# Value projections one block later in the first stage of an attention and feed-forward layer

**Trace summary.** The page is one execution under the profiler, slowest core; times in us unless marked ns, Lnnn a source line. Parts: engine busy times, 40 slices in busy tenths (PEclk is TensorE's granted clock), DMA queues, the critical chain, the costliest instruction groups (busy, mean ns, idle before and its releaser), DMA issues.

```text
span 2345.1 us, 24009 instructions; the slowest of 8 cores (2334.2 to 2345.1 us)
## 1 busy us (share of the span) xinstructions
PE 2058.0 (88%) x9424; PEld 907.3 (39%) x9424; DVE 444.5 (19%) x592; ACT 950.3 (41%) x947; POOL 67.1 (3%) x87
## 2 busy tenths in 40 slices
PE   0766699888777986999999999999999999999971
PEld 0333244222222343444444444444444444444441
DVE  1111100443323343000111100111000110011134
ACT  4332344777666243333332333332333323333324
POOL 1100000410000000000000000000000000000000
PEclk9887799999999998999999999999999999999995
DMA  6311045621000233444553444553444534445525
GB/s 190 135 54 54 27 157 169 184 68 47 1 1 2 89 108 125 151 155 155 160 188 101 154 158 144 179 180 101 151 145 159 189 118 144 152 154 164 185 81 216
DMA packets 75566, 298.66 MB, mean 127 GB/s; under 512 B 8512, under 2 KB 8640, under 8 KB 69056
## 3 DMA queue, kind: packets, MB, share of 16 engines
q1 hardware_dynamic: 70848, 263.58, 34.8%
q0 software_dynamic: 4608, 33.56, 4.2%
HBM read 280.33 MB, written 16.78 MB: 127 GB/s over the span
## 4 chain that ended last, share of the span: by engine, by line
PE 78%; ACT 12%; issue 5%; DVE 3%; DMA 2%; ACTq 0%; DVEq 0%; SPq 0%; POOL 0%; POOLq 0%
PE ps_b L668 19%; PE ps_a L676 19%; PE ps_a L709 9%; PE ps_b L709 9%; ACT pt L451 6%; PE ps_a L402 3%; PE ps_a L442 3%; PE ps_a L584 3%; PE ps_a L323 2%; PE ps_a L308 2%; PE ps_b L584 2%; PE ps_b L402 1%; PE ps_b L323 1%; DMA wst<-wk_pe 1%; ACT h1t L358 1%
## 5 line engine op out<-in xcount | busy, mean ns | idle before, releaser
L249 ACT CAST wbf<-wst 128x1024 bf16<-128x1024 f32 x384 | 393.9, 1044 | 497.9 <-DMA wst<-wgu_pe 256.9
L668 PE MATMUL ps_b<-h2f,wbf 128*128 128x512 bf16 x2048 | 454.7, 380 | 4.0 <-ACT wbf L249 4.0
L676 PE MATMUL ps_a<-h2f,wbf 128*128 128x512 bf16 x2048 | 452.5, 379 | 0.0
L668 PEld LDWEIGHTS ps_b<-h2f,wbf 128*128 128x128 bf16 x2048 | 200.9, 98 | 247.4 <-issue 7.3
L676 PEld LDWEIGHTS ps_a<-h2f,wbf 128*128 128x128 bf16 x2048 | 200.4, 98 | 241.7
L688 DVE TENSOR_TENSOR a_sb<-silu_t,ps_a 128x1024 bf16<-128x1024 f32 x64 | 78.2, 1222 | 817.6 <-PE ps_a L676 679.1
L709 PE MATMUL ps_a<-a_sb,wbf 128*128 128x512 bf16 x1024 | 226.2, 379 | 5.9 <-DVE a_sb L688 5.9
L451 ACT ACTIVATE pt<-ps_a 128x2048 bf16<-128x2048 f32 x112 | 189.2, 1689 | 99.1 <-PE ps_a L442 99.1
L709 PE MATMUL ps_b<-a_sb,wbf 128*128 128x512 bf16 x1024 | 226.2, 379 | 0.0
L684 ACT ACTIVATE silu_t<-ps_b 128x1024 f32<-128x1024 f32 x64 | 65.6, 1024 | 353.1 <-PE ps_b L668 353.1
L469 DVE TENSOR_TENSOR pt<-pt,msk 128x2048 bf16<-128x2048 bf16 (+1 forms) x112 | 109.4, 978 | 348.6 <-ACT pt L451 338.6
(11 more groups left out here) (106 smaller groups left out, 1122.0 us busy)
## 6 DMA issues: line engine op xcount, KB each, us to landing
wst<-wgu_pe SPq DMA_DIRECT2D x256, 512.0 KB, 4.2
wst<-wd_pe SPq DMA_DIRECT2D x128, 512.0 KB, 4.5
xt<-x_kv POOLq DMA_DIRECT2D x16, 1024.0 KB, 6.1
wst<-wq_pe SPq DMA_DIRECT2D x32, 512.0 KB, 4.1
wst<-wo_t SPq DMA_DIRECT2D x32, 512.0 KB, 4.3
xo<-x_kv POOLq DMA_DIRECT2D x8, 1024.0 KB, 7.1
wst<-wk_pe SPq DMA_DIRECT2D x8, 512.0 KB, 5.2
wst<-wv_t SPq DMA_DIRECT2D x16, 256.0 KB, 3.8
```

The lines of the kernel that those rows point to most:

```text
L249: fn = [lambda g, d=dst_ap, sl=slot, n=n: g.copy(d, sl.ap()[:, 0:n])]
L668: fns.append(lambda t, c=c, ts=ts, rg=rg: t.matmul(PB[ts], wbf[rg].ap()[:, c * 128:(c + 1) * 128], h2f.ap()[:, c * 1024 + ts * 512:c * 102 ...
L676: fns.append(lambda t, c=c, ts=ts, ru=ru: t.matmul(pa[:, ts * 512:(ts + 1) * 512], wbf[ru].ap()[:, c * 128:(c + 1) * 128], h2f.ap()[:, c * ...
```

**Old kernel.**

| what | value |
|---|---|
| time, median of 3 runs | 2346.4 us (2343.89 to 2676.61) |
| profiled execution, its own time | 2347.18 us |
| its span, slowest core | 2345.1 us |
| spans of the 8 cores | 2334.2 to 2345.1 us |
| TensorE busy (matmuls) | 2058.0 us, 88% |
| ScalarE busy | 950.3 us, 41% |
| VectorE busy | 444.5 us, 19% |
| granted TensorE clock, 120 to 150 us / 180 to 210 us / 300 to 330 us | 0.89 / 0.66 / 1.00 |
| TensorE busy in the same three stretches of 30 us | 24.08 / 19.02 / 30.00 us |

**Reference program.**

```python
def attn(x, Wq, Wk, Wv, Wo):            # 16 query heads, 4 key/value heads of 128
    q, k, v = x @ Wq.T, x @ Wk.T, x @ Wv.T
    att = q @ k.T / sqrt(128)           # per head; causal, window 1024, 4 sink tokens
    return (softmax(mask(att)) @ v) @ Wo.T

def ffn(h, w_gate_up, w_down):          # 2048 -> 2 x 8192 -> 2048
    gate, up = split(h @ w_gate_up.T)
    return (silu(gate) * up) @ w_down.T

# x: (4, 2048, 2048) f32
x = x + layernorm(attn(layernorm(x), Wq, Wk, Wv, Wo))
x = x + layernorm(ffn(layernorm(x), w_gate_up, w_down))
```

**Change tried.** Each block's value projection is issued one block later: at the start of an iteration, ahead of the block's own normalisation and transposes, all waiting value projections but the newest are issued. The key projections of three groups move from the end of an iteration to the start of the next. The last two value projections and the last key projections come after the loop. The number of instructions stays the same.

```diff
     for idx, tb in enumerate(TB_ORDER):
...
         sx = STT[par][4]
+        if idx >= 6:
+            while len(vback) > 1:
+                vproj(vback.pop(0))
+        if idx == 4:
+            for m in range(4):
+                kproj(m, 2)
+        elif idx == 8:
+            for m in range(4):
+                kproj(m, 3)
+        elif idx == 12:
+            for m in range(4):
+                kproj(m, 0)
         em.task("gpsimd",
...
                 reads=["pC", "pZ"], writes=[f"h1_{tb}_0", f"h1_{tb}_1"])
-        if idx < 6:
-            vback.append(tb)
-        else:
-            while vback:
-                vproj(vback.pop(0))
-            vproj(tb)
-        if idx == 3:
-            for m in range(4):
-                kproj(m, 2)
-        elif idx == 7:
-            for m in range(4):
-                kproj(m, 3)
-        elif idx == 11:
-            for m in range(4):
-                kproj(m, 0)
-        elif idx == 15:
-            for m in range(4):
-                kproj(m, 1)
+        vback.append(tb)
+
+    while vback:
+        vproj(vback.pop(0))
+    for m in range(4):
+        kproj(m, 1)
 
     stage_wq(0)
     stage_wq(1)
```

**Estimate beforehand.** The prediction took the first 290 us as a serial loop between ScalarE and TensorE, with mostly TensorE's waits after it. Savings of 19 + 1.3 + 5.5, about 25 us or 1.1%, gave 2321 us, range 2312 to 2331.

**Effect.** Change in run time: -1.5%.

The changed kernel takes 2309.67 us (median of 8 runs, 2308.3 to 2312.21) against 2346.79 us for the kernel before in the same comparison. The ratio is 0.9847, 95% interval 0.9835 to 0.9859: 1.5% faster.

What follows compares the result with a forecast made beforehand.

Steps and rivals of the forecast that it cites:

- Nine waits of 2.1 us ahead of the projections go: From the eighth block on, the ScalarE copy runs beside the previous block's projection, saving 9 x 2.1 = 19 us.
- The 3.82 us ahead of each transpose group stay: Eviction still precedes the next Ln on ScalarE, so these gaps stay; one of 5.10 us becomes about 3.8, saving 1.3 us.
- The weights are there in time: From 90 us on GpSimd has only two instructions of 0.53 us, x loads and no casts, so the weights are there.
- The clock gives 5 to 6 us: Some eight lone value projections come down from about 6.0 to 5.3 us each, saving 5 to 6 us.
- The rival: Shorter loops leave TensorE's clock low; three key groups at half speed lose 41 us against 19 gained: about 2368 us; chance unstated.
- What is saved in this stage shifts the end one for one: After the first 290 us the chain of waits is mostly TensorE's, so savings there should shorten the whole time equally.

**Why the prediction was wrong, though its mechanism was right.**

The forecast was 2321 us, from about 25 us of savings (its terms, 19 + 1.3 + 5.5, make 25.8), with 2312 to 2331 us as its range; 2309.67 us were measured, 36 to 37 us less than before. The main cause of the gain is the wait for the copy: in the kernel before, each of nine lone value projections (one projection between two groups of transposes) waited 2.10 us for ScalarE's copy of its own block, with TensorE idle. With the new order kept and only this wait put back, the kernel took 2346.0 us, the time before; so the wait carries the whole gain, directly and through the clock. Part by part, in sums over the stretch from the sixth block's transposes to the query projection (200.5 us before, 166.8 us after, 33.7 us shorter):

- *Nine waits of 2.1 us ahead of the projections go, 19 us in all.* Right: 9 x 2.10 = 18.9 us, and after the change no projection has idle time ahead of it; the copy of 1.87 us runs inside the projection.
- *The 3.82 us ahead of each transpose group stay, and one gap of 5.10 us becomes 3.8.* Right: 3.82 us ten times after the change; with a gap of 4.11 us that became 3.82, the saving is 1.6 us.
- *The weights are there in time.* Right: the first projection starts at 88.64 us, where the sixth block's transposes end, without idle time.
- *The clock gives 5 to 6 us, by eight lone projections that go from about 6.0 to 5.3 us.* This is the term that failed. The clock gave 13.2 us. The projections together fell from 79.6 to 69.9 us in the chain of waits, 9.7 us: nine lone ones went from 5.97 to 4.71 us in the mean, and the slow start of one more run of two projections, at the end, took 1.7 us back. The ten transpose groups from the seventh block on fell from 16.2 to 12.7 us, 3.5 us that the sum did not have. 18.9 + 1.6 + 9.7 + 3.5 = 33.7 us.
- *The rival: the shorter loop leaves TensorE at the low level, the key groups run at half speed, and the time is 2368 us.* It did not happen: a key group took 13.82 us after and 13.83 before, and the granted clock over the stretch rose from 0.76 to 0.89.
- *What is saved in this stage shifts the end one for one.* Not quite: in the mean of the cores the span lost some 3 us more than the stretch did, and no run shows why. With the stretch's 33.7 us alone the time would have been about 2312.7 us, just inside the range, so that it came out below the range is owed to these 3 us as well as to the clock's term.

Why the clock's term was too small: its price of 5.3 us came from a single projection of the kernel before, the one that followed its transposes without a wait, and was taken as what eight loops would pay, with their transposes left as they were. The price itself was read 0.2 us too high: the row of 8.78 us begins before its transposes end, and the chain of waits has 8.58 us, which leaves 5.1. That loop also had slow transposes of 1.87 us, behind a gap of 5.10 us. After the change the transposes and the lone projection of a loop took 6.2 us together in eight of nine loops, with the slow part now on the one and now on the other (1.05 and 5.15 us, 1.86 and 4.31 us), and 4.5 us in the other one (1.05 and 3.47 us); before they took 6.9 to 7.9 us. In most loops before, the low level of the clock, 1.2 GHz, held from the start of the transposes into the projection; after the change it covers less of the loop. That the shorter gap of 3.82 us is what made the loops cheaper than the one that gave the price is likely, but no run shows it by itself.

That the clock hangs on TensorE's idle time here is shown from both sides. With five throwaway matmuls (their result is overwritten) in each of the nine waits of the kernel before, which left the waits where they were, the same stretch took 183.6 us in place of 200.5 us, and the kernel 2330.11 us. With 15 throwaway matmuls ahead of each transpose group of the changed kernel, 0.59 us of the 3.82 us stayed idle, the granted clock from 100 to 240 us was 1.00, the stretch took 151.9 us and the kernel 2299.06 us. With eight, 2.09 us stayed idle, the clock still fell in most loops, and the time did not change (2308.55 to 2311.84 us in three of four runs). The Trainium skill describes such a loop on its page "TensorE: Matmul & The Clock Gate", section "HAM oscillation — how this bites in real kernels": a wait in every tile, for a transfer there, lets the clock drop, so that the penalty is paid per tile and not once. The trace agrees: the granted clock over the stretch was 0.76 with both idle times in the loop, 0.89 with one, and 0.98 with nearly none, and eight of nine loops of the changed kernel still paid it.

What stays open: the direct and the clock's part do not add up cleanly. Filling the waits alone brought 17 us, while by rows the change got 13 us from the clock. The rows suggest why: in the kernel before with its waits filled, part of the slow time falls on the throwaway matmuls (1.75 to 2.34 us for five, where 1.1 us is the estimate for full clock, at which 15 took 3.40 us), in a wait that is there anyway; in the changed kernel that wait is gone, and the slow time falls on the projection. No run shows that this is the whole difference.

**What to carry to other kernels.**

Where two in-order engines hand one block back and forth, give the waiting engine the previous block's work in the wait: the order of issue alone did it here, with no more memory or instructions, since `h1f` holds every block anyway. Price such a wait on TensorE at its length plus what the matmuls after it lose at the low clock; here 18.9 us of waits came with 13 us of clock. And read what a loop would cost at another clock from several loops, with the idle time ahead of each, and from all of TensorE's rows in a loop together: the slow time moves from one row to the next, and some loops have none.

**What the runs showed that was not expected.**

Added work that computes nothing made the kernel faster: 150 throwaway matmuls in the remaining gaps took the changed kernel from 2309.67 to 2299.06 us. About half as many (80) gave nothing that the whole kernel's time shows, so the gain is far from proportional to the idle time that is filled.

The slow stretch also drifts through the loop: in five successive lone loops of the changed kernel, without a key group between the last three, the transposes took 1.86, 1.63, 1.55, 1.32 and 1.10 us and the projections after them 4.31, 4.54, 4.64, 4.87 and 5.10 us. The sum stays at 6.2 us; only the place at which the clock changes moves. It is the same loss in each of these loops, seen on different instructions, so a mean per line says little about it.
